# Two message stages of a graph network: rows loaded one chunk earlier, and node rows stored column by column

**Profiler page.** How to read it: one execution, slowest core, us unless ns; L and a number is a source line. 1 busy time by engine, 2 the same in 40 slices (tenths; PEclk the granted TensorE clock), 3 DMA queues, 4 the chain that set the end, 5 groups by cost and what they waited for, 6 DMA issues and landing times. The chain is left out here.

```text
span 27161.2 us, 315919 instructions
## 1 busy us (share of the span) xinstructions
PE 16179.7 (60%) x98805; PEld 12079.2 (44%) x98808; DVE 16979.6 (63%) x40579; ACT 3692.9 (14%) x7407; POOL 19454.9 (72%) x17570
## 2 busy tenths in 40 slices
PE   4200000046666656888854888888888367777773
PEld 3200000035555534666633444444444256666662
DVE  9466666437777734666652666666666457676764
ACT  0000000022222221111101111111111011111110
POOL 0477777667777746777753777777777678888885
PEclk6555555555555556888865888888888678888886
DMA  3111111111111100111120111111111200000002
GB/s 123 46 32 33 32 33 32 26 18 32 31 31 32 31 16 20 24 25 24 25 71 10 20 19 19 19 20 19 19 19 19 68 19 20 21 20 21 20 21 69
DMA packets 1032557, 815.73 MB, mean 30 GB/s; under 512 B 602134, under 2 KB 922910, under 8 KB 1028512
## 3 DMA queue, kind: packets, MB, share of 16 engines
q0 software_dynamic: 561792, 189.30, 5.6%
q1 hardware_dynamic: 366264, 291.81, 4.1%
q10 hardware_dynamic: 104400, 333.49, 3.1%
HBM read 416.39 MB, written 396.80 MB: 30 GB/s over the span
## 5 line engine op out<-in xcount | busy, mean ns | idle before, releaser
L1352 POOL DMA_INDIRECT msgs<-msg_msg,msg_pos x4875 | 6814.5, 1398 | 1566.6 <-issue 1449.1
L873 POOL DMA_INDIRECT gat_got<-table,gat_idx x6250 | 5967.9, 955 | 1909.1 <-issue 1904.8
L1562 POOL DMA_INDIRECT sheaf_got<-table,sheaf_idx x3125 | 3245.9, 1039 | 953.3 <-issue 952.5
L1262 PE MATMUL sheaf_dps<-sheaf_dhotq,sheaf_dleft 128*128 128x392 bf16 x18000 | 3312.7, 342 | 0.7 <-DVE sheaf_dhotq L1247 0.7
L1262 PE MATMUL msg_dps<-msg_dhotq,msg_dleft 128*128 128x392 bf16 x16500 | 3282.7, 354 | 0.0
L1380 DVE TENSOR_TENSOR_SCAN msg_own<-keep_d,msg_own,msg_ex 128x25 f32<-128x25 f32 x6000 | 1091.0, 258 | 2412.1 <-DMA msg_ex<-ex 2412.1
L1403 PE MATMUL msg_fps<-ident,msg_outer 128*128 128x128 f32 x9375 | 1699.7, 332 | 1471.7 <-DVE msg_outer L1389 1471.7
L335 PE MATMUL hist_s_counts<-hist_s_hot_k,hist_s_hot_a 128*98 128x128 bf16 x3125 | 362.8, 313 | 3575.1 <-DVE hist_s_hot_k L288 3575.1
L1176 PE MATMUL place_look_ps<-place_nexts,place_hot_at 98*128 98x128 f32 x5000 | 1629.6, 466 | 1336.1 <-DVE place_same L1084 921.7
L1262 PEld LDWEIGHTS sheaf_dps<-sheaf_dhotq,sheaf_dleft 128*128 128x128 bf16 x18000 | 1818.5, 102 | 1262.0 <-issue 179.4
L1262 PEld LDWEIGHTS msg_dps<-msg_dhotq,msg_dleft 128*128 128x128 bf16 x16500 | 1740.6, 111 | 1136.3 <-issue 316.2
(11 more groups left out here) (465 smaller groups left out, 27670.1 us busy)
## 6 DMA issues: line engine op xcount, KB each, us to landing
gat_got<-table,gat_idx POOLq DMA_INDIRECT x6250
msg_ex<-ex SPq DMA_DIRECT2D x250, 400.0 KB
gat_sums<-gat_acc ACTq DMA_DIRECT2D x125, 675.0 KB, 3.3
msgs<-msg_msg,msg_pos POOLq DMA_INDIRECT x4875
tail_m<-msgs SPq DMA_DIRECT2D x75, 800.0 KB, 6.3
src_sums<-tail_acc ACTq DMA_DIRECT2D x75, 800.0 KB
gat_sums<-gat_acc ACTq DMA_DIRECT2D x125, 425.0 KB, 2.7
ex<-zeros ACTq DMA_DIRECT2D x25, 2000.0 KB
```

Source lines behind the costliest of these rows:

```text
L873: pool.indirect_dma_start(got[b][:, j, :], None, table, bass.IndirectOffsetOnAxis(idx[b][:, j:j + 1], 0)).then_inc(gathered[b], 16)
L1262: last = pe.matmul(self.acc[:, n, 0:self.BQ], left[:, s_, t, :], hot_q[:, t, n * self.BQ:(n + 1) * self.BQ], start=False, stop=False, skip ...
L1352: pool.indirect_dma_start(msgs, bass.IndirectOffsetOnAxis(pos[b][:, j:j + 1], 0), msg[b][:, j, :], None).then_inc(scattered[b], 16)
L1562: pool.indirect_dma_start(got[b][:, j, :], None, table3, bass.IndirectOffsetOnAxis(idx[b][:, j:j + 1], 0)).then_inc(gathered[b], 16)
```

**Timings so far.**

| what | value |
| --- | --- |
| median of 3 runs | 27099.24 us (27094.47 to 27100.72) |
| the profiled execution | 27162.9 us; its span, first to last instruction, 27161.2 us |
| stage msg1 in the span | about 10400 to 13880 us |
| stage msg3 in the span | about 21870 to 26770 us |
| busy share of the span | PE 60%, DVE 63%, ACT 14%, POOL 72% |

**Reference program.**

```
# layer 2 (message stage msg1)
m   = silu(einsum('ei,ej,ijh->eh', x[dst], edge_attr_8, W_msg_tp) * norm)
agg = segment_sum(m @ W_msg_lin * norm_lin, src)
...
# layer 4 (message stage msg3)
mats = (edge_attr_16 @ kernel + bias).reshape(-1, 16, 16)
agg  = segment_sum(einsum('eij,ej->ei', mats, x[dst]), src)
```

**Patch.** SP's work for a chunk is cut in two parts, `rows` and `places`, and run by `run_turns_late`, so that `rows` of chunk `i+1` is issued before `places` of chunk `i`. The loop of that function, which the kernel has already for DVE, is

```
-                own = [sb(f"{name}_own{b}", [P, fills, CW], F32, ctx) for b in range(2)]
+                own = [sb(f"{name}_own{b}", [P, CW, fills], F32, ctx) for b in range(2)]
...
-                    def body(i, b, turn, first):
+                    def rows(i, b, turn, first):
                         if not first:
                             sp.wait_ge(outered, i - 1)
                         sp.dma_start(att[b][:, :, :], attr_v[:, bass.ds(i * CW, CW), :]).then_inc(att_in[b], 16)
                         sp.dma_start(ex[b][:, :, :], ex_v[:, bass.ds(i * CW, CW), :]).then_inc(ex_in[b], 16)
+
+                    def places(i, b, turn, first):
                         if not first:
                             sp.wait_ge(scattered[b], 16 * cp * turn)
                             sp.sem_inc(let_in, 1)
                         sp.dma_start(pos[b][:, :], pos_rows[:, bass.ds(i * CP, cp)]).then_inc(pos_in[b], 16)
                         sums.load(sp, i, b, first)
-                    run_turns(sp, NCH, body)
+                    run_turns_late(sp, NCH, rows, places)
...
-                            last = dve.tensor_tensor_scan(own[b][:, f, :], kp, ex[b][:, :, f], own[1 - b][:, f, CW - 1:CW],
+                            last = dve.tensor_tensor_scan(own[b][:, :, f], kp, ex[b][:, :, f], own[1 - b][:, CW - 1, f:f + 1],
...
-                        mine = own[b][:, 0:D, :].rearrange("p f t -> p t f")
+                        mine = own[b][:, :, 0:D]
...
-                return dve.tensor_tensor(msg[:, :, :], prod, own[:, D:2 * D, :].rearrange("p f t -> p t f"), ALU.add)
+                return dve.tensor_tensor(msg[:, :, :], prod, own[:, :, D:2 * D], ALU.add)
```

More of the change, by code:

```diff
@@ L1361, in _ @@
                     dve.wait_ge(first_got, 16)
-                    start.link(dve.tensor_copy(own[1][:, :, CW - 1], first_row[:, 0:fills]))
+                    start.link(dve.tensor_copy(own[1][:, CW - 1, :], first_row[:, 0:fills]))
                     sums.vector_start(dve)
```

**Outcome.** Run time went down by 3.1%.

The changed kernel takes 26254.72 us (median of 4 runs, 26249.96 to 26264.96) where the kernel before takes 27099.98 us (27094.47 to 27113.98). The ratio is 0.9688, with a 95% interval of 0.9671 to 0.9705: 845 us less. The prediction was 26268 us, 13 us above.

A forecast was written before the change was run, and what follows sets the result against it. POOL issuing scatters bounds msg1 and msg3. A shorter msg3 product saves 124 x 6.70 = 831 us of 27162.9, giving 26331.9, less 63.7 to the median: 26268 us, range 26162 to 26374, widened to 26150 to 26410.

The forecast's parts named there:

- POOL bounds both stages: msg1 and msg3 run as fast as POOL issues scatters: 27.8 and 38.9 us a chunk before the change.
- the earlier loads are worth nothing: In msg1 and msg3, reordering SP's loads only moves DVE's wait, with 12.2 us to spare in msg3: no gain.
- The wait for `ex`: The msg3 scans wait 2412.1 us for this load; predicted off the path, with a 0.01 chance that it counts.
- The cover: POOL's own issue time hides the load reordering; without it, reordering would be worth up to 2412.1 us.
- The product at 6.83 us: The msg3 outer product, reading node features without a jump, falls from 13.53 to 6.83 us.
- The strided writes of the scans: Scans writing 64 or 128 bytes apart take no longer; upper bound 5.9 us a msg3 chunk, in free DVE time.
- The slower rival: Strided scans hold POOL's scatters in msg1 and msg3, 947 us lost against 831 gained: 27215 us, chance 0.03.
- The hold: A scatter begun during the outer product waits until it ends: per msg3 chunk 12.9 us lost before, 6.2 after.
- the sum: A msg3 chunk takes 25.5 + 6.2 + 0.5 = 32.2 us; 124 x 6.70 = 831 us gained, msg1 unchanged.
- The hold beside the one-hot work: In msg3, a scatter beside DVE's one-hot work takes 1.44 us, losing 0.47 us a chunk.
- The open phase: When a scatter starts inside the product may shift: 75 us either way in each stage, 106 us together.
- PE stays under the chunk: In msg3 PE's 30.1 us stays under 32.2 us; the contrary case, 26863 us, had chance 0.04.

The follow-up runs named there:

- the cut: The changed kernel with the outer product of both stages cut into 5 instructions: 25510.02 us, ratio 0.9382; with the old order of loads also, 25441.45 us, 0.9383.
- the pair of added instructions: The changed kernel with one unused vector instruction behind each msg3 product: with two SBUF inputs 26911.62 us, ratio 0.992; with one SBUF input 26338.6 us, 0.9685.
- 5 and 25 pieces: The changed kernel with the outer product cut into 5 instructions in msg1 and 25 in msg3: 25438.0 us, ratio 0.9383.

**Why the prediction was right.**

- **POOL bounds both stages, and the earlier loads are worth nothing.** Right. The loads alone give 0.9993, the layout alone the whole gain. The wait for `ex` moved to `finish`, as foreseen. Not foreseen was a second new wait of 2.0 us a chunk for the key (line 1230): SP loads it after the same landing that releases `finish`, so it comes 2 us late. It falls into DVE's free time. The cover that the prediction named (POOL's issue time) could even be thinned in msg3 by the cut without the loads counting, since PE then took its place (busy for 2767.57 of 2800 us with the old order of the loads).
- **The product at 6.83 us.** Right: 6.828 us. The price came from two rows of other products, and exchanging the loops showed that the jump of the innermost operand alone makes the difference.
- **The strided writes of the scans cost nothing.** Right: 259 ns against 258, and scatters amid them have a median of 0.97 us. The slower rival fell with that.
- **The hold.** Right in kind, and shown by the pair of added instructions, not only by the times standing side by side. In size: 32.2 us a chunk was predicted and 32.0 measured. Long scatters make 2833.9 / 109.45 - 20 x 0.969 = 6.5 us a chunk, against 6.2 + 0.5 in the sum. On average over the 123 chunks the scatter is caught 0.44 us into the product; before it was 0.57, where the prediction worked with 0.53. The hold beside the one-hot work, which the sum left at 0.5 us a chunk, fell to some 0.24 (29.5 / 123).
- **The open phase.** It came out small in sum: 14 us between the 831 us of the sum and the 845 measured, against 106 us allowed. That is luck in part, since larger terms cancelled. Added up over a stage as time above the median scatter, the holds beside the msg3 products lost 1580.9 us before and 770.6 after, 810 us less and not 123 x 6.70 = 824; the smaller holds of msg3 (scatters of 1.02 to 2 us, most of them beside the one-hot work) lost 33 us less (62.9 and 29.5). In msg1, whose time the sum left as it was, the holds beside the products grew by 38 us (322.2 to 360.4) and the smaller ones shrank by 29 (112.1 to 83.0). The reordered loads did this: with the loads alone the products of msg1 cost POOL 359.5 us, with the layout alone 322.3. They shift the phase, then, at next to no net cost.
- **PE stays under the chunk.** Right, but closer than the text made it sound. PE's wait for the product fell from 8.8 to 274.8 / 109.45 = 2.5 us a chunk, and with the next 4.7 us off the chunk, to 2800 / (2055 / 20) = 27.3 us with 5 and 25 pieces, PE became the bound.

**What to carry to other kernels.**

Look first for the engine that never waits: here DVE's longest wait (2412 us) was free, and a line with no wait at all set the time: its hold showed only as a longer instruction (mean 1641 against a median of 972 ns). When GpSimd issues the DMAs that bound a stage, ask which vector instructions with two SBUF inputs run beside them, and shorten those: read the innermost operand without a jump, by layout or by exchanging loops, or cut them into a few pieces of about a scatter's length. Cutting on top of the change brought the kernel from 0.969 to 0.938 of the kernel before, but measure the piece size, since very small pieces gave the hold back.

**What was not expected of the hardware.**

- 25 back-to-back pieces hold a scatter for all the rest of the product in msg1 (128 elements, one each 0.21 us) and, in the old layout, in most chunks of msg3 (256 elements with a jump, one each 0.61 us), but not in the new layout of msg3 (256 elements, one each 0.34 us). Which property of the stream of pieces decides this stays open.
- 32 scans in a row, which have two SBUF inputs as well (one each 0.18 us), hold next to nothing: of the 620 scatters amid them in the changed kernel the median takes 0.97 us and none more than 1.07. The Trainium skill ("SBUF — State Buffer", section "Who interferes with whom") says that such an instruction contends with a GpSimd one that reads SBUF. The products agree with that; the scans do not decide it, since a hold to the end of one so short would hardly show, as with the pieces of 0.34 us, which cost a scatter 0.07 us each. Why the pieces of 0.21 us hold one to the end of the row and the scans don't, no run here tells.
- PE ran at a mean granted clock of 0.98 in msg3 when it never waited for the product (the kernel with 5 and 25 pieces), at the upper of its two levels (2.4 GHz) for 95% of the stretch, against 0.81 and 63% before, and its work for a chunk fell from 30.1 us to 2767.54 / (2055 / 20) = 26.9 us.
